# Scan stage: convolution sums in PSUM, loops written out, and the low half of x made by VectorE

### What does this kernel compute?

```python
# combining the experts' rows (K = 2 rows for each token)
out = jnp.einsum('tk,tkd->td', cw, y_tk)
x = x + out
# scan layer: x (16, 256, 256); K = 16 taps from cond_1024; N = 64
x_pad = jnp.pad(x, ((0, 0), (K - 1, 0), (0, 0)))
conv = conv_b + sum((x_pad[:, k:k + L, :] * conv_w[k, 0] for k in range(K)))
proj = conv @ Wp + bp
B_t = jax.nn.softplus(proj[..., :N])
C_t = jnp.tanh(proj[..., N:])
u = x @ Ws + bs
# state = decay * state + dt * b_t * u_t ;  y_t = c_t * state
return y @ Wo + bo
```

### What was edited?

The two convolution sums move from SBUF to PSUM, each updated in place; the last step of the even sum is written to SBUF, so that the joining add has one operand of each kind. To make room, the two p_u tiles share one PSUM tensor and p_x has one buffer in place of two, so the transposes of a pair are split in two parts (after the taps 3 and 8), and each waits until ScalarE has emptied p_x. x_lo is made by VectorE at the head of each convolution, where GpSimd made it before. The loops of VectorE, ScalarE and TensorE are written out.

```diff
--- before.py
+++ after.py
@@ -720,17 +720,18 @@
     wpk = wpr[2]
     sp_a = sb("sp_a", [NS, 2]); sp_e = sb("sp_e", [NS, 2]); sp_l = sb("sp_l", [NS, 2]); sp_v = sb("sp_v", [NS, 2])
     prod = sb("prod", [NS, 1]); decay = sb("decay", [NS, L]); bias = sb("bias_bc", [P, 1])
-    acc = [[sb(f"acc{q}_{r}", [P, PAIR, L]) for r in range(2)] for q in range(2)]
     conv = [sb(f"conv{q}", [P, PAIR, L]) for q in range(2)]
     zz = [sb(f"zz{q}", [NS, C2]) for q in range(2)]; az = sb("az", [NS, C2]); ez = sb("ez", [NS, C2]); lz = [sb(f"lz{q}", [NS, C2]) for q in range(2)]
     ct = [sb(f"ct{q}", [NS, C2]) for q in range(2)]; uu = [sb(f"uu{q}", [NS, C2]) for q in range(2)]
     rz = sb("rz", [NS, C2]); bt = sb("bt", [NS, C2]); d1 = sb("d1", [NS, C2]); st = sb("st", [NS, C2])
     yy = [sb(f"yy{q}", [NS, C2]) for q in range(2)]
     p_bc = [pb(f"p_bc{q}", [P, C2]) for q in range(2)]
-    p_u = [pb(f"p_u{q}", [NS, C2]) for q in range(2)]
+    p_uu = pb("p_uu", [P, C2])
+    p_u = [p_uu[q * NS:(q + 1) * NS, :] for q in range(2)]
+    acc = [pb(f"p_acc{q}", [P, PAIR, L]) for q in range(2)]
     p_2 = [pb(f"p_2{q}", [P, PAIR, L]) for q in range(2)]
-    p_x = [pb(f"p_x{q}", [P, KD, L]) for q in range(2)]
-    p_b = p_x[0][:, 0, 0:1]
+    p_x = pb("p_x", [P, KD, L])
+    p_b = p_x[:, 0, 0:1]
     ydram, get, cw, ident = mem["ydram"], mem["get_seq"], mem["cw_seq"], mem["ident"]
     TILES = PAIR * L // P
     yk = [[sb(f"yk{k}_{j}", [P, D]) for j in range(TILES)] for k in range(TOP)]
@@ -789,12 +790,6 @@
                     nc.gpsimd.indirect_dma_start(yk[k][j][:, :], None, ydram, bass.IndirectOffsetOnAxis(get[:, b, k, h:h + 1], 0),
                                                  bounds_check=NSLOTS - 1, oob_is_err=False).then_inc(gathered[j], 16)
 
-        def rest(n):
-
-            pool.wait_ge(x1_out, XO * (n + 1))
-            b = slice(n * PAIR, (n + 1) * PAIR)
-            pool.tensor_tensor(x1r[1][:, b, PAD:LP], x1[:, 1, b, PAD:LP], x1r[0][:, b, PAD:LP].bitcast(F32), ALU.subtract).then_inc(x1_split, 1)
-
         fetch(0)
         for k in range(KD):
             pool.memset(x1[:, k, :, 0:PAD], 0.0).then_inc(padded, 1)
@@ -803,12 +798,8 @@
         for h in range(2):
             pool.tensor_tensor(x1r[h][:, :, 0:PAD], pad, pad, ALU.add).then_inc(padded, 1)
         pool.memset(x2[:, :, :, 0:1], 0.0).then_inc(padded, 1)
-        rest(0)
-        fetch(1)
         for n in range(1, NP_):
-            if n + 1 < NP_:
-                fetch(n + 1)
-            rest(n)
+            fetch(n)
 
         pool.wait_ge(x2_ready, KD + 1)
         pool.wait_ge(padded, KD + 3)
@@ -828,8 +819,8 @@
             for s in range(PAIR):
                 act.wait_ge(x1_turned, PAIR * n + s + 1)
                 b = bass.ds(n * PAIR + s, 1)
-                nc.scalar.activation(x1[:, :, b, PAD:LP].rearrange("p k o t -> p k (o t)"), p_x[s][:, :, :], ACT.Copy).then_inc(x1_out, 1)
-                nc.scalar.activation(x1r[0][:, b, PAD:LP].rearrange("p o t -> p (o t)"), p_x[s][:, 1, :], ACT.Copy).then_inc(x1_out, 1)
+                nc.scalar.activation(x1[:, :, b, PAD:LP].rearrange("p k o t -> p k (o t)"), p_x[:, :, :], ACT.Copy).then_inc(x1_out, 1)
+                nc.scalar.activation(x1r[0][:, b, PAD:LP].rearrange("p o t -> p (o t)"), p_x[:, 1, :], ACT.Copy).then_inc(x1_out, 1)
 
         def body(i, q):
             n = 2 * i + q
@@ -844,7 +835,7 @@
             act.wait_ge(exp_ready, n + 1)
             nc.scalar.activation(lz[q][:, :], ez[:, :], ACT.Ln, bias=1.0).then_inc(ln_ready, 1)
             act.wait_ge(u_sum, n + 1)
-            nc.scalar.activation(uu[q][:, :], p_u[q][:, :], ACT.Identity, bias=bs[:, :]).then_inc(u_ready, 1)
+            nc.scalar.activation(uu[q][:, :], p_u[q], ACT.Identity, bias=bs[:, :]).then_inc(u_ready, 1)
 
         def out(i, q):
             n = 2 * i + q
@@ -855,7 +846,7 @@
 
         rows_out(0)
         rows_out(1)
-        with act.Fori(0, NP_ // 2 - 1) as i:
+        for i in range(NP_ // 2 - 1):
             for q in range(2):
                 body(i, q)
                 rows_out(i * 2 + q + 2)
@@ -907,20 +898,22 @@
         def convolve(i, q):
             n = 2 * i + q
             dve.wait_ge(x1_out, XO * n + XO)
+            b = slice(n * PAIR, (n + 1) * PAIR)
+            V.tensor_tensor(x1r[1][:, b, PAD:LP], x1[:, 1, b, PAD:LP], x1r[0][:, b, PAD:LP].bitcast(F32), ALU.subtract).then_inc(x1_split, 1)
             for k in range(TAPS):
                 a = acc[k % 2]
                 if k < 2:
                     if k == 0:
-                        V.tensor_scalar(a[0][:, :, :], tap(0, i * 2 + q, k), cnd[:, 0, k:k + 1], cb[:, 0:1], ALU.mult, ALU.add).then_inc(part, 1)
+                        V.tensor_scalar(a[:, :, :], tap(0, i * 2 + q, k), cnd[:, 0, k:k + 1], cb[:, 0:1], ALU.mult, ALU.add).then_inc(part, 1)
                     else:
-                        V.tensor_scalar(a[0][:, :, :], tap(0, i * 2 + q, k), cnd[:, 0, k:k + 1], None, ALU.mult).then_inc(part, 1)
+                        V.tensor_scalar(a[:, :, :], tap(0, i * 2 + q, k), cnd[:, 0, k:k + 1], None, ALU.mult).then_inc(part, 1)
                 else:
                     dve.wait_ge(part, TAPS * n + k - 1)
-                    V.scalar_tensor_tensor(a[(k // 2) % 2][:, :, :], tap(0, i * 2 + q, k), cnd[:, 0, k:k + 1],
-                                           a[1 - (k // 2) % 2][:, :, :], ALU.mult, ALU.add).then_inc(part, 1)
+                    to = conv[q] if k == TAPS - 2 else a
+                    V.scalar_tensor_tensor(to[:, :, :], tap(0, i * 2 + q, k), cnd[:, 0, k:k + 1],
+                                           a[:, :, :], ALU.mult, ALU.add).then_inc(part, 1)
             dve.wait_ge(part, TAPS * n + TAPS)
-            r = (TAPS // 2 - 1) % 2
-            V.tensor_tensor(conv[q][:, :, :], acc[0][r][:, :, :], acc[1][r][:, :, :], ALU.add).then_inc(conv_ready, 1)
+            V.tensor_tensor(conv[q][:, :, :], conv[q][:, :, :], acc[1][:, :, :], ALU.add).then_inc(conv_ready, 1)
 
         def step(i, q):
             n = 2 * i + q
@@ -948,7 +941,7 @@
         dve.wait_ge(padded, KD + 2)
         convolve(0, 0)
         combine(1, 1)
-        with dve.Fori(0, NP_ // 2 - 1) as i:
+        for i in range(NP_ // 2 - 1):
             combine(i * 2 + 2, 0)
             convolve(i, 1)
             step(i, 0)
@@ -966,16 +959,15 @@
         nc.tensor.matmul(p_b, wp[:, 1, :], cb[:, 1:2], start=True, stop=True).then_inc(bias_sum, 1)
         pe.wait_ge(setup, TAPS + 2)
 
-        def turn(n):
-            for s in range(PAIR):
-                if not isinstance(n, int) or n:
-                    pe.wait_ge(x1_out, XO * (n - 1) + 2 * s + 2)
-                for h in range(L // P):
-                    j = s * (L // P) + h
-                    pe.wait_ge(whole_ready, TILES * n + j + 1)
-                    for k in range(KD):
-                        last = nc.tensor.transpose(p_x[s][:, k, h * P:(h + 1) * P], whole[j][:, k * P:(k + 1) * P], ident[:, :])
-                last.then_inc(x1_turned, 1)
+        def turn(n, s):
+            if not isinstance(n, int) or n or s:
+                pe.wait_ge(x1_out, XO * n + 2 * s)
+            for h in range(L // P):
+                j = s * (L // P) + h
+                pe.wait_ge(whole_ready, TILES * n + j + 1)
+                for k in range(KD):
+                    last = nc.tensor.transpose(p_x[:, k, h * P:(h + 1) * P], whole[j][:, k * P:(k + 1) * P], ident[:, :])
+            last.then_inc(x1_turned, 1)
 
         HALVES = ((0, 0), (0, 1), (1, 0))
 
@@ -988,12 +980,12 @@
                 for a, b in HALVES:
                     nc.tensor.matmul(p_bc[q][:, :], wpr[a][:, k, :], x1r[b][:, bass.ds(n * PAIR, PAIR), k:k + L],
                                      start=(k == 0 and a + b == 0), stop=False)
-                if k == 3 and more:
-                    turn(n + 1)
+                if k in (3, 8) and more:
+                    turn(n + 1, k // 8)
             pe.wait_ge(conv_ready, n + 1)
             nc.tensor.matmul(p_bc[q][:, :], wp[:, 0, :], conv[q][:, :, :], start=False, stop=True).then_inc(bc_sum, 1)
             for k in range(KD):
-                last = nc.tensor.matmul(p_u[q][:, :], ws[:, k, :], tap(k, n, PAD), start=(k == 0), stop=(k == KD - 1))
+                last = nc.tensor.matmul(p_u[q], ws[:, k, :], tap(k, n, PAD), start=(k == 0), stop=(k == KD - 1))
             last.then_inc(u_sum, 1)
 
         def out(i, q):
@@ -1005,11 +997,13 @@
 
         pe.sem_inc(x2_ready, 1)
         pe.wait_ge(bias_ready, 1)
-        turn(0)
+        for s in range(PAIR):
+            turn(0, s)
         pe.wait_ge(padded, KD + 2)
         project(0, 0, False)
-        turn(1)
-        with pe.Fori(0, NP_ // 2 - 1) as i:
+        for s in range(PAIR):
+            turn(1, s)
+        for i in range(NP_ // 2 - 1):
             project(i, 1)
             out(i, 0)
             project(i + 1, 0)
```

### Where does the old version spend its time?

The page is one execution under the profiler, slowest core; times in us unless marked ns, Lnnn a source line. Parts: engine busy times, 40 slices in busy tenths (PEclk is TensorE's granted clock), DMA queues, the critical chain, the costliest instruction groups (busy, mean ns, idle before and its releaser), DMA issues.

```text
span 2662.7 us, 56710 instructions
## 1 busy us (share of the span) xinstructions
PE 2249.4 (84%) x22074; PEld 1749.6 (66%) x22074; DVE 1787.1 (67%) x5382; ACT 1037.6 (39%) x3115; POOL 659.3 (25%) x518
## 2 busy tenths in 40 slices
PE   6888888810699999488579999999998999999997
PEld 5777777710588888355456776666676677666675
DVE  4555555520677775588558787778885877787874
ACT  2333333300233222233335445555443544555542
POOL 0000000035000000577133331223531343223330
PEclk9999999999999999788779999999998999999999
DMA  5000000013523231332100000000001000000000
GB/s 223 3 3 3 3 3 3 3 56 89 136 85 113 78 91 29 114 92 62 64 1 1 1 1 1 1 1 1 24 9 37 13 13 13 13 17 17 13 17 16
DMA packets 62350, 97.33 MB, mean 37 GB/s; under 512 B 13851, under 2 KB 47215, under 8 KB 61023
## 3 DMA queue, kind: packets, MB, share of 16 engines
q1 hardware_dynamic: 48919, 68.24, 8.1%
q0 software_dynamic: 8832, 25.64, 3.1%
q10 hardware_dynamic: 4352, 0.07, 0.1%
HBM read 59.38 MB, written 34.54 MB: 35 GB/s over the span
## 4 chain that ended last, share of the span: by engine, by line
PE 29%; DVE 16%; ACT 4%; issue 2%; POOL 0%; DMA 0%; ACTq 0%; DVEq 0%; POOLq 0%
PE bank L1342 6%; PE bank L1358 5%; PE bank L1416 4%; PE bank L1315 3%; PE bank L1392 2%; DVE qk_rows L1604 2%; PE bank L1405 2%; DVE ss L1609 2%; PE bank L1385 2%; PE bank L1383 2%; PE bank L1371 1%; DVE pr L1649 1%; DVE xn_raw L1676 1%; DVE pr L1637 1%; DVE rs L1608 1%
## 5 line engine op out<-in xcount | busy, mean ns | idle before, releaser
L1260 POOL TENSOR_TENSOR qk_rows<-qk_rows,rs 128x512 f32<-128x512 f32 x128 | 165.3, 1291 | 810.5 <-DVE rs L1608 810.5
L603 ACT ACTIVATE gelu<-p_h,b 128x360 f32<-128x360 f32 x192 | 107.8, 562 | 262.6 <-PE p_h L551 262.6
L446 POOL DMA_INDIRECT slots<-rows,put x64 | 62.6, 978 | 584.4 <-DVEq L1783 565.2
L1637 DVE CUSTOM_DVE_ANT_0 pr<-bank,mask 128x128 f32<-128x128 f32 (+1 forms) x512 | 158.2, 348 | 64.5 <-PE bank L1385 62.2
L1315 PE MATMUL bank<-wqkv_hi,hs_hi 128*128 128x512 f32 x384 | 165.7, 432 | 12.9 <-DVE wqkv_lo L1181 12.9
L1342 PE MATMUL bank<-xn_hi,w1f_hi 128*128 128x512 f32 (+1 forms) x352 | 147.4, 419 | 27.2 <-ACT on L1510 21.7
L1533 ACT ACTIVATE sq<-bank 128x512 f32<-128x512 f32 x128 | 76.5, 597 | 223.2 <-PE bank L1315 180.2
L565 PE MATMUL p_y<-w_hi,hid_hi 128*120 128x256 f16 x576 | 157.0, 273 | 0.0
L565 PE MATMUL p_y<-w_hi,hid_lo 128*120 128x256 f16 x576 | 157.0, 273 | 0.0
L565 PE MATMUL p_y<-w_lo,hid_hi 128*120 128x256 f16 x576 | 156.9, 272 | 0.0
L271 DVE SCALAR_TENSOR_TENSOR keep<-t_f,cell 128x32 f32<-128x32 f32 x256 | 49.0, 192 | 159.0 <-ACT t_f L208 159.0
(11 more groups left out here) (281 smaller groups left out, 7186.9 us busy)
## 6 DMA issues: line engine op xcount, KB each, us to landing
w_raw<-in_L_ffn_W SPq DMA_DIRECT2D x16, 1024.0 KB, 7.4
slots<-zero SPq DMA_DIRECT2D x9, 960.0 KB, 21.4
rin<-slots SPq DMA_DIRECT2D x24, 360.0 KB, 3.9
expert_rows<-yout POOLq DMA_DIRECT2D x24, 360.0 KB, 4.2
xt<-in_xT_tb SPq DMA_DIRECT2D x4, 1024.0 KB, 10.1
xr<-in_x_rows SPq DMA_DIRECT2D x8, 512.0 KB, 4.2
x_kept<-x SPq DMA_DIRECT2D x16, 256.0 KB, 2.4
x_chunk<-x_kept SPq DMA_DIRECT2D x16, 256.0 KB, 2.7
```

What stands on the lines that cost most here:

```text
L603: nc.scalar.activation(gelu[u % 3][:, :], p_h[u % 3][:, :], ACT.Gelu, bias=b1[c // CPE][:, j:j + 1], scale=1.0 / W_SCALE).then_inc(gelu_re ...
L1260: nc.gpsimd.tensor_tensor(t, t, rs[m % 2][:, :], ALU.add).then_inc(added, 1)
L1637: last = V.tensor_tensor_reduce(out=pr[g][b % 3][:, i:j], in0=bank[S_BANKS[g]][:, i:j], in1=mask[:, i:j], scale=-1.0, scalar=3e38, op0=ALU ...
```

### How long did it take before?

| what | value |
|---|---|
| time, median of 3 runs (lowest to highest) | 2667.91 us (2664.66 to 2668.66) |
| profiled execution: its own time / its span | 2664.42 us / 2662.7 us |
| whole span, busy: PE / DVE / ACT / POOL | 84% / 67% / 39% / 25% |
| stretch 1158 to 1182 us (24 us), busy: PE / DVE / ACT / POOL | 20.18 / 20.11 / 9.41 / 19.49 us |
| granted TensorE clock in 24 us stretches from 1134 us on | 0.86, 0.93, 0.79, 0.93, 0.79, 0.93 |
| L923 (two operands from SBUF, 128x512), x8: min / median | 691 / 692 ns |
| first and last start of L923; first and last start of L994 | 1106.3 and 1272.2 us; 1109.6 and 1277.3 us |
| fifth pair: first L989 on PE / first L914 on DVE | 1193.42 us / 1195.97 us |
| load of the next stage's weights, wqkv_raw, in the chain that ended last | from 1296.63 us, 6.57 us |

### What was predicted before the run?

The prediction took VectorE to set the beat in a scan stage of some 210 us. Five beats at -19 us, +3 us at the end and +2 us for first and last pairs made -14 us: 2654 us, range 2643 to 2669.

### Faster or slower?

The kernel now needs 0.82% less time.

| what | before | after |
|---|---|---|
| time, median of 4 runs each (lowest to highest) | 2667.75 us (2664.66 to 2668.66) | 2645.38 us (2642.84 to 2648.20) |
| ratio of the times | | 0.9918, 95% interval 0.9901 to 0.9936 |
| profiled execution: its own time / its span | 2664.42 / 2662.7 us | 2645.81 / 2643.8 us |
| stage: first wpk_raw on VectorE to the load of the next weights | 1076.0 to 1296.6: 220.6 us | 1080.9 to 1278.1: 197.2 us |

The kernel got 22.4 us faster. The stage itself lost 23.4 us; the spans of the two profiled executions differ by only 18.9 us, mainly because the work ahead of the stage took 4.9 us longer in that of after. Over all profiled executions of this study the stage began between 1076.0 and 1083.0 us, so the stage is compared by its own length here.

The account below looks back on a forecast made before the run.

Parts of the forecast that it names:

- The gathers pass under a convolution whose sums are in PSUM: GpSimd's gathers in the scan stage: eight in some 10.5 us under VectorE's convolution, done before they are wanted.
- A beat of VectorE (one pair) falls from 23.7 to about 19.9 us: Scan stage, from one convolution to the next: waits and stretched row saved, subtraction and PSUM operands added, 23.7 to 19.9 us.
- waits of 3.4: VectorE's waits for gathered rows in a steady beat: about 3.4 us lost from each.
- the subtraction: x_lo made on VectorE instead of GpSimd: adds 0.7 us to a beat, the price of L923.
- the convolution: VectorE's convolution steps with operands in PSUM: perhaps 0.5 us added to a beat.
- The five beats: The beats with late gathers, pairs 2 to 6: about -19 us together.
- The stretched row as a saving of 1.7 us: VectorE's row that took 2.21 us, stretched by x_lo on GpSimd: a steady beat loses 1.7 us of it.
- Given back at the end: +3 us for TensorE, which would lose a lead of 2.6 us: End of the stage, hanging on TensorE: projections start 0.7 us behind the convolution's head, not 2.6 us ahead; +3 us.
- Given back by the first and last pairs: +2 us: First and last pairs pay for the subtraction without gain, and the single p_x serialises the opening transposes: +2 us.

### Why was the prediction right, and where its sum was wrong?

The main cause of the measured 22.4 us is the place of the convolution's sums. While they were in SBUF, one gather of the experts' rows in each of five pairs sat on GpSimd for 9.1 to 9.7 us, until VectorE's convolution was over or all but over, and VectorE then waited for the rows; with the sums in PSUM the same gathers take 1.00 us. With the sums put back in SBUF and all else as changed, the kernel took 2669.5 us, against 2645.4 us changed and about 2668 us before. With the sums in PSUM and x_lo back on GpSimd it took 2641.9 us. VectorE's written-out loop is worth nothing that can be measured: put back as a loop it gave 2645.4 us, and written out alone in the kernel before 2668.6 us. The loops of ScalarE and TensorE were not put back by themselves; written out beside sums in SBUF they gained nothing (the 2669.5 us). The move of x_lo is worth nothing by itself either: alone it gave 2671.2 us.

Step by step:

- **The gathers pass under a convolution whose sums are in PSUM.** Right. The stuck one took 9.7 us with two operands in SBUF and 1.00 us with one. By the Trainium skill, "SBUF — State Buffer", section "Who interferes with whom", a VectorE instruction with two SBUF inputs contends with a GpSimd instruction that reads SBUF, and one with at most one SBUF input, outside the two-port modes, does not. The gather reads its row numbers, get_seq, from SBUF. By that rule the sums in PSUM free the gathers, and the trace agrees: the gather that stuck takes 1.00 us, and the first of a pair, which falls on the two-input subtraction x_lo, 1.87 us against 1.28 us with x_lo back on GpSimd. In two places the traces show no hold-up where the rule alone would have contention. With only one of the two sums in PSUM every other step still had two SBUF inputs, and no gather was delayed by them (1.00 us each, 2646.0 us for the kernel). And in the first convolution of the kernel before, all of whose running sums were in SBUF, the gathers took 1.01 to 1.41 us.
- **A beat of VectorE (one pair) falls from 23.7 to about 19.9 us.** Right in kind, a microsecond too little. It fell from 23.67 to 18.93 us. Row by row: combining a pair 8.61 to 3.17 us (-5.44, where waits of 3.4 and a stretched row of 1.7 made -5.1 in the prediction); the subtraction +0.60, forecast at 0.7; the convolution 10.86 to 11.30 us (+0.44, forecast at 0.5: its first two steps cost 0.52 us more with a PSUM output, the other fourteen 0.07 us less); the scan steps 4.20 to 3.86 us (-0.34), which the prediction left out. The five beats from the head of the second convolution to that of the seventh took 23.1 to 24.2 us before, 118.8 us together; after, four took 18.9 us and one 21.05, 96.8 us together: -22.0 where -19 was forecast.
- **The stretched row as a saving of 1.7 us.** The prediction laid the stretched row of VectorE (2.21 us in place of 0.48) to x_lo on GpSimd, and that was right: with x_lo moved alone that row took 0.49 us. But it counted the stretch as a saving beside the waits, and it was part of the same wait for the last gather: the next row's wait grew from 0.40 to 2.15 us, and the kernel took 2671.2 us. The 1.7 us were saved in the changed kernel because the gathers land in time; with x_lo back on GpSimd and the sums in PSUM no row that combines a pair is stretched in the middle beats either.
- **Given back at the end: +3 us for TensorE, which would lose a lead of 2.6 us.** This is the step that failed. In the middle beats TensorE had that lead over VectorE's convolution and lost it as forecast: its projections then started 0.7 us behind VectorE's head. At the end of the kernel before it had no lead to lose. There the product with y of the sixth pair stood ahead of the last projection and waited 2.96 us for VectorE's yy, so the last projection started at 1264.04 us, 2.1 us behind the head of VectorE's last convolution (1261.92). In the kernel after, TensorE comes to it without a wait, at 1247.03 us, 3.3 us behind the head (1243.72): a slip of 1.2 us in place of 3.3. And the last projection itself became 1.5 us shorter, 11.30 in place of 12.84 us, which the prediction did not count: before, right behind the idle 2.96 us, the granted clock over its first 3.7 us was 0.55, near the 1.2 GHz level, and after it was 1.00 throughout. From the head of the last convolution to the load of the next weights it was 34.7 us before and 34.4 after.
- **Given back by the first and last pairs: +2 us.** The opening, from the start of the stage to the head of the second convolution, grew by 1.4 us (48.9 to 50.3 us), in the main through p_x's single buffer: between the two halves of the first pair TensorE idled 1.02 us for ScalarE, and VectorE waited 3.19 us for x_hi in place of 1.92. The beat before the last convolution, though, fell from 18.2 to 15.8 us, where a loss was forecast. In the kernel before, the last x_lo on GpSimd was stuck for 5.70 us and the halves for the next stage, which GpSimd makes behind it, then ran against VectorE's scan steps; in the kernel after, those halves start 42 us earlier in the stage and cost one other beat 2.1 us (21.05 in place of 18.93 us), which is within the -22.0 us above.

The sum of what was measured: 1.4 - 22.0 - 2.4 - 0.3 = -23.3 us in the stage, where -14 was forecast. Of the 9 us between them, 3 are the beats, and 6 the two ends, which were to cost 5 us and gave 1.3. The mechanism of the gain was foreseen; the time (2645.4 us against a forecast of 2654) lies within the range because the range was wide, not because the sum was right.

The product with y in the two kernels and the start of the last projection behind it, TensorE's timeline, before and then after; the bracket of the first row is the wait ahead of both:

```profile
1262.13 1.98 PE L1004 MATMUL p<-yy,wo_s 64*128 64x512 f32 x4 [2.96 <-DVE yy L943]
1264.04 0.52 PE L989 MATMUL p_bc<-x_hi,wpk_hi 128*128 128x512 f32 x1
```

```profile
1245.12 1.98 PE L996 MATMUL p<-yy,wo_s 64*128 64x512 f32 x4
1247.03 0.50 PE L981 MATMUL p_bc<-x_hi,wpk_hi 128*128 128x512 f32 x1
...
1258.33 1.02 PE L986 MATMUL p_bc<-conv,wp 128*128 128x512 f32 x2
```

And GpSimd's timeline of the kernel before, where its last x_lo is stuck behind a convolution:

```profile
1249.42 5.70 POOL L796 TENSOR_TENSOR x_lo<-x,x_hi 128x512 fp32r<-128x512 f32 x1 [8.24 <-ACT x_hi L832]
```

### What carries over to other kernels?

An instruction of GpSimd that lasts as long as a series on VectorE is probably blocked by it: look at which operands the series reads from SBUF before moving its work elsewhere. Here one PSUM operand in every other step of the series was enough (9.7 us to 1.0 us), and neither VectorE's loop nor the other work on GpSimd mattered. When a row is stretched and the next row waits for a transfer, measure from start to start across both before counting the stretch as a saving; and before pricing a lost lead at the end of a stage, look up in the last beats whether the lead is there, and at which clock the work behind it ran.

### What did the runs show of the hardware that was not expected?

- In every kernel with the sums in SBUF the first convolution let the gathers pass: with the sums put back in SBUF they took 1.02 to 1.11 us there, and from the second convolution on one of each pair took 9.72 us. VectorE's series of steps is the same. Nor is it the moment at which a gather meets the series. In the kernel before, a gather that began 0.88 us into the first series took 1.41 us and the six behind it 1.01 to 1.03 us; with the sums put back, one that began 0.5 us into the first series took 1.11 us, and one that began 0.5 us into the second took 9.72 us. What decides stays open. GpSimd's and VectorE's timeline of the kernel before, in the first convolution:

```profile
1097.80 1.41 POOL L789 DMA_INDIRECT yk<-expert_rows,get_seq  x1 [0.30 <-issue]
```

```profile
1096.92 9.35 DVE L919 SCALAR_TENSOR_TENSOR acc<-x,cnd,acc 128x512 f32<-128x512 f32 x14
```

- With the sums put back in SBUF each blocked gather ended 0.14 us after the end of the joining add, the last instruction of the series. The Trainium skill, "SBUF — State Buffer", section "A bandwidth-pool intuition that's wrong (but worth ruling out)", tells of a GpSimd DMA that stays blocked until about 115 ns after VectorE's end, measured with a copy; the trace agrees with that to 0.03 us, here for adds with two SBUF inputs. One gather of the kernel before got away sooner: it took 9.07 us and ended 0.22 us after the last step, while the joining add still ran.
- With its running sum in PSUM the 128x512 step came every 0.658 us, in SBUF every 0.662 us; the plain multiplication by a scalar came every 0.65 to 0.72 us with a PSUM output and every 0.39 to 0.46 us in SBUF.
- The register instructions of VectorE's loop (57 ns each, 78 of them in the convolutions within the loop) left the kernel's time unchanged: 2645.44 us with them, 2645.38 us without.
